# Masked attention: its first norm moved into the experts' stage, and its norms stored as rows and loaded transposed

## The edit

- In the experts' stage VectorE takes the statistics of the finished `x2`, GpSimd makes the factors, ScalarE applies the norm, and GpSimd splits it into a high and a low half in rows (`split_rows`) and then adds the masked attention's output bias to `x2`. The halves go to a DRAM scratch `xn`. `hf` gets two buffers in place of four, `moe_t` two in place of three.
- The masked attention loads `xT` from `xn` by a transposing DMA (`columns_in`), and loads `x` only for the residual. Its first norm, its transposition, the halves of it and the bias task are gone.
- Its second norm is split in rows by GpSimd (`rows1`), stored so, and loaded transposed by the spiking block. The transposition `t_1` and its halves on ScalarE and VectorE are gone.
- The lists of tasks of the masked attention are reordered on all engines, its small products in PSUM share two banks in place of three, and the constant rows of `kS` are filled ahead of the first pair.

```diff
+    def split_rows(self, g, u, to, s_high, done):
+
+        s = u.slot
+        self.s_xn.wait(g, u)
+        settle(g, self.ticks_g)
+        g.tensor_copy(to[:, :, 0, :], self.xn[s][:, :, :]).then_inc(s_high.sem, 1)
+        s_high.wait(g, u)
+        settle(g, self.ticks_g)
+        g.tensor_tensor(to[:, :, 1, :], self.xn[s][:, :, :], to[:, :, 0, :], ALU.subtract).then_inc(done.sem, 1)
+
...
+
+
+def rows_out(sp, dst, rows):
+    return sp.dma_start(dst.rearrange("(a s) n -> s a n", a=PAIR), rows.rearrange("p a w d -> p a (w d)"))
+
+
+def columns_in(sp, to, src):
+
+    return sp.dma_start(to.rearrange("p w b n -> p (w b) n"), src, transpose=True)
...
-            plan = [(4, "t_max"), (7, "t_y"), (9, "t_1"), (1, "q"), (6, "y1"), (7, "o"), (0, "t_x"), (5, "y0")]
-            shared = (("t_max", "y1", "t_x"), ("t_y", "q", "o"), ("t_1", "y0"))
+            plan = [(6, "y1"), (7, "o"), (6, "t_y"), (5, "y0"), (3, "t_max"), (0, "q")]
+            shared = ((), ("y1", "o", "y0"), ("t_y", "t_max", "q"))
...
+                def load_xT(u):
+                    s_q.wait(sp, u.back(2))
+                    d_xt.inc(columns_in(sp, xT[u.slot][:, :, :, :], io["xn"][u.no]), u)
+
+                def load_r(u):
+                    s_x1.wait(sp, u.back(2))
+                    d_x.inc(sp.dma_start(u.of(xin)[:, :, :], xv[u.no]), u)
+
                 def load_c(u):
...
                 def store_h(u):
+                    if not first:
+                        s_hr.wait(sp, u)
+                        d_h.inc(rows_out(sp, h_out[u.no], hr[u.slot][:, :, :, :]), u)
+                        return
                     s_hl.wait(sp, u)
                     s_hh.wait(sp, u)
                     d_h.inc(sp.dma_start(h_out[u.no], hT[u.slot][:, :, :, :]), u)
...
-                    tasks = [(9, store_x1), (4, load_c), (0, load_x), (5, store_max), (3, stack_q), (5, place_max),
-                             (10, store_h), (2, store_q), (2, stack_k)]
+                    tasks = [(3, store_q), (3, stack_k), (5, store_max), (7, load_r), (3, stack_q), (4, load_c),
+                             (5, place_max), (0, load_xT), (8, store_x1), (10, store_h)]
...
+                def fill_k(i):
+                    for n, at in enumerate((32, 96), len(m3) + 2 * i + 1):
+                        fill(kS[i][at:at + 32, :, :], p2(M_X), n)
+                if not first:
+                    for i in range(len(kS)):
+                        fill_k(i)
 
...
+                def rows1(u):
+                    d_h.wait(p, u.back(2))
+                    ln1.split_rows(p, u, hr[u.slot], s_hrh, s_hr)
+
                 if first:
                     tasks = [(9, rstd1), (2, norm0), (3, bias_x), (4, maxima)]
                 else:
-                    tasks = [(7, bias_x), (3, norm0), (6, ctx_as_v), (6, maxima), (10, rstd1)]
+                    tasks = [(9, rstd1), (10, rows1), (4, maxima), (4, ctx_as_v)]
...
 
-                    s_xl.wait(pe, u)
...
-                    tasks = [(6, av(3)), (4, make["t_max"]), (7, make["t_y"]), (9, make["t_1"]), (5, mask_score_t(1)),
-                             (3, mask_score(1)), (5, score_t(1)), (3, score(1)), (5, av(0)), (1, make["q"]),
-                             (6, make["y1"]), (5, mask_score_t(2)), (3, mask_score(2)), (5, av(1)), (3, score(2)),
-                             (5, score_t(2)), (7, make["o"]), (3, mask_score(3)), (5, mask_score_t(3)), (3, score(3)),
-                             (5, score_t(3)), (5, av(2)), (0, make["t_x"]), (5, make["y0"]), (2, mask_score(0)),
-                             (4, mask_score_t(0)), (2, score(0)), (4, score_t(0))]
+                    tasks = [(3, mask_score(2)), (6, make["y1"]), (5, av(0)), (3, score(2)), (5, mask_score_t(2)),
+                             (7, make["o"]), (3, mask_score(3)), (5, score_t(2)), (3, score(3)), (5, av(1)),
+                             (6, make["t_y"]), (5, mask_score_t(3)), (2, mask_score(0)), (5, score_t(3)),
+                             (2, score(0)), (5, av(2)), (5, make["y0"]), (4, mask_score_t(0)), (3, make["t_max"]),
+                             (2, mask_score(1)), (4, score_t(0)), (5, av(3)), (2, score(1)), (0, make["q"]),
+                             (4, mask_score_t(1)), (4, score_t(1))]
...
                                    ACT.Copy, scale=p2(-LN_X - W_X)).then_inc(s_gl.sem, 1)
 
...
-                    tasks = [(1, hi_x), (5, expo(0)), (4, copy_max), (6, copy_y(1)), (7, hi_y), (5, expo(1)),
-                             (1, hi_q), (9, hi_h), (8, norm1), (5, expo(2)), (5, copy_y(0)), (5, expo(3))]
+                    tasks = [(8, hi_y), (7, expo(3)), (10, norm1), (5, copy_max), (6, expo(0)), (7, copy_y(1)),
+                             (6, expo(1)), (2, hi_q), (6, expo(2)), (6, copy_y(0))]
...
-                    tasks = [(1, lo_x), (6, norm_y(0)), (3, row_max(0)), (0, norm0_stats), (7, lo_y), (3, row_max(1)),
-                             (1, lo_q), (6, norm_y(1)), (3, row_max(2)), (9, lo_h), (7, add_x), (3, row_max(3)),
-                             (7, norm1_stats)]
+                    tasks = [(6, norm_y(0)), (3, row_max(1)), (8, norm1_stats), (6, norm_y(1)), (3, row_max(2)),
+                             (1, lo_q), (7, add_x), (3, row_max(3)), (6, lo_y), (2, row_max(0))]
...
+                def store_rows(u):
+                    s_xr.wait(sp, u)
+                    d_xr.inc(rows_out(sp, io["xn"][u.no], xr[u.slot][:, :, :, :]), u)
+
                 def store(u):
-                    s_x2.wait(sp, u)
+                    s_xb.wait(sp, u)
                     d_o.inc(sp.dma_start(x2v[u.no], x2[u.slot][:, :, :]), u)
-                run_steps(sp, [(0, load), (3, store)], units, 3)
+                run_steps(sp, [(0, load), (3, store_rows), (3, store)], units, 3)
...
+                    ln.rstd(g, u)
+                    ln.shift(g, u)
+
+                def rows(u):
+                    d_xr.wait(g, u.back(2))
+                    ln.split_rows(g, u, xr[u.slot], s_xrh, s_xr)
+
+                def bias(u):
+
+                    x = x2[u.slot][:, :, :]
+                    g.tensor_tensor(x, x, late["bo_b"][:, :].unsqueeze(1).to_broadcast([P, PAIR, D]),
+                                    ALU.add).then_inc(s_xb.sem, 1)
+                run_steps(g, [(2, factors), (2, rows), (2, bias)], units, 3)
 
             @block.tensor
             def _(pe):
...
-                run_steps(act, [(1, read)] + [(1, gelu(n)) for n in range(NC)], units, 3)
+
+                def norm(u):
+                    s_xr.wait(act, u.back(1))
+                    ln.apply_act(act, u, x2[u.slot])
+                run_steps(act, [(1, read)] + [(1, gelu(n)) for n in range(6)] + [(2, norm)]
+                          + [(1, gelu(n)) for n in range(6, NC)], units, 3)
...
+                def norm_stats(u):
+                    s_x2.wait(v, u)
+                    ln.stats(v, u, x2[u.slot])
...
+                    if n == 3:
+                        tasks.append((2, norm_stats))
...
-                    d_h.inc(sp.dma_start(hT[u.slot][:, :, :, :], io["h3"][u.no]), u)
+                    d_h.inc(columns_in(sp, hT[u.slot][:, :, :, :], io["h3"][u.no]), u)
...
             io[name] = nc.dram_tensor(f"{name}_scratch", (n_seq, S, D), F32, kind="Internal").ap()
-        for name in ("h", "h3"):
-            io[name] = nc.dram_tensor(f"{name}_scratch", (n_seq // PAIR, P, 2, KB, PAIR * S), F16, kind="Internal").ap()
+        io["h"] = nc.dram_tensor("h_scratch", (n_seq // PAIR, P, 2, KB, PAIR * S), F16, kind="Internal").ap()
+        for name in ("xn", "h3"):
+            io[name] = nc.dram_tensor(f"{name}_scratch", (n_seq // PAIR, PAIR * S, 2 * D), F16, kind="Internal").ap()
```

More of the change, by code:

```diff
@@ L358, with __init__ @@
 class Norm:
-    def __init__(self, k, name, c, ticks_v, ticks_g, valid):
+    def __init__(self, k, name, c, ticks_v, ticks_g, valid, products=2):
         self.c, self.ticks_v, self.ticks_g, self.valid = c, ticks_v, ticks_g, valid
@@ L371, in __init__ @@
         self.rs = [k.sb(f"{name}_rs{i}", [P, PAIR], F32) for i in range(2)]
-        self.xn = [k.sb(f"{name}_xn{i}", [P, PAIR, D], F32) for i in range(2)]
+        made = [k.sb(f"{name}_xn{i}", [P, PAIR, D], F32) for i in range(products)]
+        self.xn = [made[i % products] for i in range(2)]
         self.s_st = k.sig(f"{name}_s_st", PAIR)
@@ L461, in attention @@
         four = lambda name, shape, dt: [k.sb(f"{name}{i}", shape, dt) for i in range(4)]
-        xin = [k.sb(f"xin{i}", [P, PAIR, D], F32) for i in range(NX)]
+        xin = [k.sb(f"xin{i}", [P, PAIR, D], F32) for i in range(NX if first else 2)]
         cin = two("cin", [P, PAIR, D], F32)
@@ L479, in attention @@
         x1 = two("x1", [P, PAIR, D], F32)
-        hT = two("hT", [P, 2, KB, PAIR * S], F16)
+        hT = first and two("hT", [P, 2, KB, PAIR * S], F16)
+        hr = first or two("hr", [P, PAIR, 2, D], F16)
         gl = two("gl", [P, PAIR, EXP], F32)
@@ L494, in attention @@
```

(64 more changed lines are left out.)

## The program it belongs to

```python
x = x + _L0_xattn_ref(_layernorm(x), ctx, ctx, ...)      # attention, 16 heads
x = x + _L0_ffn_ref(_layernorm(x), ...)                  # two experts of eight per sequence
x = x + _L1_xattn_ref(ctx, ctx, _layernorm(x), mask, 16, ...)   # masked attention
x = x + _L1_ffn_ref(_layernorm(x), ...)                  # 256 -> 1024 -> 256, then spikes

def _layernorm(x, axis=-1, eps=1e-05):
    m = jnp.mean(x, axis=axis, keepdims=True)
    v = jnp.var(x, axis=axis, keepdims=True)
    return (x - m) / jnp.sqrt(v + eps)

def _L1_xattn_ref(values, keys, query, mask, heads, Wv, Wk, Wq, Wo, bo):
    ...
    q = jnp.einsum('nlhd,ed->nlhe', q, Wq)
    energy = jnp.einsum('nqhd,nkhd->nhqk', q, k)
    energy = jnp.where(mask == 0, jnp.float32(-1e+20), energy)
    attn = jax.nn.softmax(energy / jnp.sqrt(jnp.float32(embed)), axis=3)
    out = jnp.einsum('nhql,nlhd->nqhd', attn, v).reshape(n, q_len, embed)
    out = out @ Wo.T + bo
```

## Baseline

| | |
|---|---|
| median of three runs | 4062.32 us |
| profiled execution, time | 4064.05 us |
| profiled execution, span | 4062.1 us |
| TensorE busy | 3863.0 us (95%) |
| VectorE busy | 2905.5 us (72%) |
| ScalarE busy | 2195.7 us (54%) |
| GpSimd busy | 1572.2 us (39%) |
| granted TensorE clock, mean | 0.976 |
| HBM read, written | 258.62 MB, 170.92 MB |

### One profiled run, no edit

One profiled execution on the slowest core, in us unless ns is written; L12 is line 12 of the kernel. 1 busy time (PEld: TensorE's weight loads), 2 busy tenths in 40 slices (PEclk: granted clock), 3 DMA queues, 4 the chain that ended last, 5 costly groups with the idle time before them and its releaser, 6 DMA issues. The chain is left out here.

```text
span 4062.1 us, 135969 instructions
## 1 busy us (share of the span) xinstructions
PE 3863.0 (95%) x48706; PEld 3024.4 (74%) x48706; DVE 2905.5 (72%) x5151; ACT 2195.7 (54%) x4607; POOL 1572.2 (39%) x2515
## 2 busy tenths in 40 slices
PE   6999999996499999999999997999999998999999
PEld 4788888884377777777777774666666667888888
DVE  4899899895555555555555554788888875777777
ACT  3777777775444444444444442566666664555554
POOL 4555555553000000000000003566666655778887
PEclk9999999997699999999999997999999999999999
DMA  4666666663511111111111112555655542222222
GB/s 122 188 193 191 189 195 197 191 184 118 162 38 36 39 36 41 39 36 38 36 41 37 37 39 68 151 168 168 170 171 169 170 134 74 79 71 79 79 72 73
DMA packets 593344, 438.43 MB, mean 108 GB/s; under 512 B 48653, under 2 KB 556760, under 8 KB 592712
## 3 DMA queue, kind: packets, MB, share of 16 engines
q1 hardware_dynamic: 591272, 429.24, 35.3%
q0 software_dynamic: 1440, 0.49, 0.1%
HBM read 258.62 MB, written 170.92 MB: 106 GB/s over the span
## 5 line engine op out<-in xcount | busy, mean ns | idle before, releaser
L1293 ACT ACTIVATE phase_loop_hf<-phase_loop_hid,phase_b1T 128x128 f32<-128x128 f32 x2048 | 586.1, 368 | 822.0 <-PE phase_loop_hid L183 821.9
L181 PE MATMUL phase_loop_hid<-phase_loop_moe_h,phase_w_hi 128*128 128x128 f16 x4096 | 734.1, 220 | 62.5 <-DMA phase_loop_moe_h<-h_scratch 62.3
L183 PE MATMUL phase_loop_hid<-phase_loop_moe_h,phase_w_lo 128*128 128x128 f16 x4096 | 731.6, 219 | 0.0
L182 PE MATMUL phase_loop_hid<-phase_loop_moe_h,phase_w_hi 128*128 128x128 f16 x4096 | 731.5, 219 | 0.0
L1261 PE MATMUL phase_loop_moe_y<-phase_w,phase_loop_hh 128*128 x2048 | 693.8, 379 | 0.2
L1034 DVE TENSOR_REDUCE phase_loop_mx<-phase_loop_score 128x8 f32<-128x1024 f32 x512 | 625.1, 1221 | 88.2 <-PE phase_loop_score L788 80.4
L955 ACT ACTIVATE phase_loop_pt<-phase_loop_scoreT 128x1024 f32<-128x1024 f32 x512 | 524.7, 1025 | 263.9 <-PE phase_loop_scoreT L821 263.0
L1306 DVE TENSOR_SCALAR phase_loop_hh<-phase_loop_hf 128x512 f16<-128x512 f32 x512 | 218.0, 426 | 587.7 <-PE phase_loop_moe_y L1263 290.6
L646 POOL MEMSET phase_loop_m<- 128x256 f16 x4 | 1.2, 312 | 1499.1 <-POOLq L170 1479.0
L1263 PE MATMUL phase_loop_moe_y<-phase_w,phase_loop_hl 128*128 x2048 | 558.2, 273 | 0.0
L181 PEld LDWEIGHTS phase_loop_hid<-phase_loop_moe_h,phase_w_hi 128*128 x4096 | 400.5, 98 | 115.0 <-issue 63.3
(11 more groups left out here) (256 smaller groups left out, 9484.9 us busy)
## 6 DMA issues: line engine op xcount, KB each, us to landing
qk_scratch<-phase_loop_qk SPq DMA_DIRECT2D x192, 256.0 KB, 2.8
phase_loop_qS<-qk_scratch SPq DMA_DIRECT2D x768, 64.0 KB, 2.8
phase_loop_cin<-in_ctx SPq DMA_DIRECT2D x128, 256.0 KB, 3.4
x_scratch<-phase_loop_x SPq DMA_DIRECT2D x128, 256.0 KB, 3.2
h_scratch<-phase_loop_hT SPq DMA_DIRECT2D x128, 256.0 KB, 2.1
phase_loop_kS<-qk_scratch SPq DMA_DIRECT2D x384, 64.0 KB, 2.5
phase_loop_kS<-ct_scratch SPq DMA_DIRECT2D x384, 64.0 KB, 2.7
phase_loop_xin<-in_x SPq DMA_DIRECT2D x64, 256.0 KB, 3.1
```

Source lines behind the costliest of these rows:

```text
L181: eng.matmul(out, l_hi, r_hi, start=start, stop=False)
L182: eng.matmul(out, l_hi, r_lo, start=False, stop=False)
L183: return eng.matmul(out, l_lo, r_hi, start=False, stop=stop)
L1293: i = act.activation(hf[n % NH][:, j, :], hid_bank[n % 4][:, j * S:(j + 1) * S], ACT.Gelu, bias=w["b1"][:, bass.ds(e * HB + (4 * half + j) ...
```

## A guess before measuring

The prediction took TensorE to bound the kernel where the change acts. From 4062 us it took off 59 for the transposes and added 2 for the seam, giving 4005, set at 4008 for unseen waits; range 3988 to 4075 us.

## Measured

The kernel needs nearly the same time, 0.17% less.

The kernel after the change took 4053.77 us, the median of 13 runs (4046.97 to 4058.45), against 4060.55 us in 13 runs of the kernel before: a ratio of 0.9983, 95% interval 0.9975 to 0.9992. It is faster by about 7 us, where 52 to 54 us had been forecast.

The account below looks back on a forecast made before the run.

Parts of the forecast that it names:

- TensorE is the limit in the masked attention: Masked attention before the change: TensorE said to bound it, busy for 733.63 of 770 us.
- Eight transposes are 0.92 us per pair, 59 us in all: Masked attention: two groups of four float32 transposes leave TensorE, about 0.48 and 0.44 us per pair, 64 pairs.
- all on the path: Masked attention: the claim that the whole 0.92 us per pair of TensorE time shortens the kernel, about 59 us.
- The next limit is VectorE, and it stays behind: Masked attention: VectorE comes next, its four maxima 4.9 of a pair's 12.8 us; losing work, it stays behind TensorE.
- the way to the other side: Masked attention, SyncE's queue: a transposing DMA of 4 us makes a pair about 13.5 us, the kernel about 4105 us.
- slower: Whole kernel: the outcome of a longer time than before the change, chance 0.18.
- the likeliest case: Whole kernel: the outcome of a shorter time than before, chance 0.77, with 4008 us predicted.
- The experts' stage takes the norm free of charge, and the seam between the stages costs 2 us: Experts' stage: norm hidden beside TensorE; at its end the last pair's chain costs about 8 us, about 6 given back.

## Looking back

### Why the prediction was wrong

**The main cause.** The change took 0.92 us per pair off TensorE in the masked attention, and nearly all of it was lost again in the same stage: 0.56 us per pair to the transposing load, mainly because it filled SyncE's queue, so that the DMAs with the queries came late and TensorE waited, and 0.33 us to a new order of tasks that costs TensorE more. SyncE waited for only 12.9 of 600 us, against 114.4 before. TensorE's waits for the queries are 17.3 us in 600, 0.37 us per pair, and after four of them its granted clock was 0.50 for 3.41 us, which costs about 0.14 us per pair more (an estimate: 108 matmuls in these four stretches, 205 in the four behind them). With the load of the normed `x` made plain, all else as after the change, the kernel took 4022.03 us against 4053.77. With that plain load and three DMAs of 32 bytes behind it, which keep SyncE 0.87 us longer per pair, it went back to 4043.62 us, so SyncE's time accounts for 21.6 of those 31.7 us. Per pair, from TensorE's matmuls in 600 us:

| | us per pair |
|---|---|
| before | 12.82 |
| eight transposes gone | -0.92 |
| new order of groups on TensorE | +0.33 |
| measured with the plain load | 12.23 |
| transposing load: waits for the queries and the lower clock after some of them | +0.56 |
| after | 12.79 |

The +0.33 is what remains between the first two rows and the measured 12.23; the groups of a pair, summed up in the timelines of the two kernels, give about 0.3.

**TensorE is the limit in the masked attention.** Right for the kernel before: busy 597.75 of 600 us.

**Eight transposes are 0.92 us per pair, 59 us in all.** The price was right: 0.49 and 0.44 us from the start of one group of four to the start of the next group. The step that failed is "all on the path": TensorE did not stay the only limit, as the next paragraph says, and the step took a pair's time on TensorE as the sum of its parts, whatever their order. The change also rewrote the order. Eight small products that stand before the other kind of small products take 0.235 us, elsewhere 0.32 to 0.33, and the new list has two such places per pair in place of four; the transposes of `yE` and `yn` went from 0.44 to about 0.5 us. One group of sixteen products got cheaper by 0.1 us. This is the second part of the miss, about 21 us over 64 pairs. No run changed the order alone; the part is read from the timeline and agrees with the plain load's 12.23 us.

**The next limit is VectorE, and it stays behind.** VectorE did stay behind, but it wasn't next. SyncE was: its DMA issues, with the ordinary gaps between them, took about 9.9 of 12.8 us per pair before and 12.3 after. The prediction named this queue as the way to the other side, and sized a slowdown at 4 us per transposing DMA. Such a DMA took 1.24 us (1.41 in the mean). That is enough to fill the queue, and a full queue takes the gain without making the kernel slower. The fault was to set one threshold, "slower", for this mechanism, and to keep the full gain in the likeliest case with 0.45 us per issue, though no row had a transposing DMA.

**The experts' stage takes the norm free of charge, and the seam between the stages costs 2 us.** Right. TensorE is busy for 1239.80 of 1240 us there, and the masked attention's first projection started at 2505.50 us against 2505.22. The gain that was measured is not the forecast one in small: it arose as the stage filled, not from pair to pair. The first pair's residual was added 8.0 us earlier than before (2571.53 us against 2579.51) and the last pair's 10.1 us earlier (3356.12 against 3366.27). At the next seam, which the prediction didn't price, 2.5 us of that went again: the spiking block's first matmul came at 3372.20 us against 3379.85.

**Could the load's own transfer be the rest?** 10.2 of the 31.7 us are left over after the run with the small DMAs. Their dose was a little smaller: 0.87 us with the gaps between the three, and one gap more, where the transposing issue takes 1.05 us more than the plain one in the mean. The count of packets isn't it: a plain load in pieces of 256 bytes took 4024.61 us. With the transposing load on ScalarE's queue SyncE had room, but the query DMAs landed in 4.4 us in place of 2.9, and the kernel took 4045.46 us, so the transposing transfer does hinder others when it runs beside them. How the 10 us divide was not settled. Moving three plain DMAs to ScalarE gave 4048.18 us, the median of five runs; in the fastest of them, the one with a trace (4036.14 us), the wait for the queries fell from 17.3 to 3.7 us in 600, but ScalarE came late with its own work. The same kind of move in the kernel before cost 9 us: relief of SyncE brought nothing there, and ScalarE is no free place for DMAs.

On this the Trainium skill, page "DMA: Bandwidth & Descriptors", section "Rules for kernel authors", says that spreading DMAs over the issuing engines only saves sequencer issue time, as they all share 16 DMA engines. The trace agrees: with three DMAs of the kernel after on ScalarE the stores of the result (x3) landed in 5.3 us against 2.9.

### What to carry to other kernels

An engine that only issues DMAs has a budget like any other: add up its issues per round before you move work to a DMA, and take the new kind of DMA as unpriced until a row shows it. When a change frees the limiting engine, list every queue's time per round and stop the gain at the next fullest one. And a list of tasks on TensorE has a price of its own, so where its order is rewritten, price the handovers, not only the matmuls.

### What the runs showed of the hardware

- A transposing DMA of 256 KB kept SyncE for 1.24 us at least; the same bytes plain took 0.35 us, and in pieces of 256 bytes 0.38 us. The transfer itself was as quick: 3.6 us from issue to landing against 3.5. The Trainium skill, page "Advanced Engine Details and Errata", section "X-Bar Transpose (TRN2)", says that transposing DMAs are as fast as regular ones; the landing times on one queue agree, the issue does not.
- A DMA issue is not of fixed length in a busy queue: after the change groups of six took from 2.7 to 5.1 us.
- Waits of 1.64 to 1.93 us in a stretch where TensorE was otherwise full were followed, four times in 600 us, by 3.41 us at a granted clock of 0.50. So a wait can cost more than its own length.
- With GpSimd at work in the experts' stage, VectorE's low halves (`hl`) took 810 ns in place of 693, and its high halves (`hh`) 464 in place of 426. The low halves that overlapped a GpSimd instruction for more than half of their time took 1160 ns in the mean, those that overlapped none 692. VectorE had the time to spare, so it cost nothing.
- Small products of 48 rows by 128 columns took 0.235 us for eight when the other kind of small products followed, and 0.32 to 0.33 us when something else did.
